# Earlier row statistics, split projections and an earlier memset in a chain of attentions and feed-forwards

### What is the reference?

```python
def _L3_xattn_ref(query, key, value, Wq, bq, Wk, bk, Wv, bv):
    q = jnp.einsum('bld,de->ble', query, Wq) + bq
    k = jnp.einsum('bld,de->ble', key, Wk) + bk
    v = jnp.einsum('bld,de->ble', value, Wv) + bv
    scores = jnp.einsum('bqe,bke->bqk', q, k)
    attn = jax.nn.softmax(scores, axis=-1)
    return jnp.einsum('bqk,bke->bqe', attn, v)

def _bitlinear(x, w):      # in _L3_ffn_ref
    return jnp.einsum('bsi,oi->bso', _act_quant(x), _weight_quant(w))
gate = jax.nn.silu(_bitlinear(x, w_gate))
up = _bitlinear(x, w_up)
return _bitlinear(gate * up, w_down)
...
x = x + _L3_xattn_ref(_layernorm(x, axis=-1), ctx_512, ctx_512, ...)
x = x + _L3_ffn_ref(_layernorm(x, axis=-1), ...)
```

### What was edited?

In the wide attention GpSimd takes the root of b+3 ahead of the low parts; TensorE projects queries before the turn and keys and values behind it; ScalarE and VectorE take the turned probabilities out ahead of the queries. In the last stage rows are normed one pair further ahead (`n_in` gets a second buffer, `up_unit` a third), and their rounding moves from odd to even tiles. In the narrow attention helper the memset of `ones` comes first on GpSimd.

```diff
@@ attention, gpsimd @@
+            pool.memset(ones[:, :], 1.0).then_inc(set_up.sem, 1)
             if returns:
                 returns.ask(pool, 0)
             root(0)
             if returns:
                 returns.ask(pool, 1)
-            pool.memset(ones[:, :], 1.0).then_inc(set_up.sem, 1)
@@ wide_attention, gpsimd @@
             for b in range(B):
+                if b + 3 < B:
+                    root(b + 3)
+                if b + 1 < B:
+                    low_v(b + 1)
                 if b + 2 < B:
                     low_kv(b + 2)
-                if b + 1 < B:
-                    low_v(b + 1)
-                if b + 3 < B:
-                    root(b + 3)
@@ scalar @@
                 weigh(b)
+                turn_out(b)
                 if b + 1 < B:
                     high(b + 1, 0)
-                turn_out(b)
-                if b + 1 < B:
                     high(b + 1, 1)
                     high_v(b + 1)
@@ tensor @@
             for b in range(B):
                 score(b)
                 if b + 2 < B:
                     flip(b + 2)
                 if b + 1 < B:
-                    project(b + 1)
+                    project_q(b + 1)
                 turn(b)
+                if b + 1 < B:
+                    project_kv(b + 1)
                 weigh(b)
@@ ternary @@
-        n_in = work.take("n_in", [P, 2, C])
+        n_in = [work.take(f"n_in{k}", [P, 2, C]) for k in range(2)]
...
-        up_unit = [[work.take(f"up_unit{k}{s}", [P, 2]) for s in range(2)] for k in range(2)]
+        up_unit = [[work.take(f"up_unit{k}{s}", [P, 2]) for s in range(3)] for k in range(2)]
@@ gpsimd @@
+            root(2)
             for n in range(NT):
-                ahead = n // 2 + 2
-                if n % 2 == 0 and ahead < pairs:
-                    root(ahead)
+                even = n % 2 == 0
+                if even and n // 2 + 3 < pairs:
+                    root(n // 2 + 3)
                 make_whole(n)
-                if n % 2 and ahead < pairs:
-                    rows_whole(ahead)
+                if even and n // 2 + 2 < pairs:
+                    rows_whole(n // 2 + 2)
@@ scalar @@
-                if n % 2 and ahead < pairs:
-                    round_rows(ahead)
-                if n % 2 == 0 and n and n // 2 + 1 < pairs:
+                if even and n // 2 + 2 < pairs:
+                    round_rows(n // 2 + 2)
+                if even and n and n // 2 + 1 < pairs:
                     flip_out(n // 2 + 1)
@@ vector @@
             def norm(p):
                 dve.wait_ge(rooted.sem, rooted.at(0, p + 1))
-                dve.wait_ge(n_whole.sem, n_whole.at(0, p))
+                dve.wait_ge(n_whole.sem, n_whole.at(0, p - 1))
...
+            statistics(2)
+            norm(2)
             for n in range(NT):
-                ahead = n // 2 + 2
+                even = n % 2 == 0
                 hide(n)
-                if n % 2 == 0 and ahead < pairs:
-                    statistics(ahead)
+                if even and n // 2 + 3 < pairs:
+                    statistics(n // 2 + 3)
                 measure(n)
                 if n == 0:
                     plant(2)
-                if n % 2 and ahead < pairs:
-                    size(ahead)
-                    units(ahead)
+                if even and n // 2 + 2 < pairs:
+                    size(n // 2 + 2)
+                    units(n // 2 + 2)
                 if n > 1:
                     store(n - 2)
-                if n % 2 == 0 and ahead < pairs:
-                    norm(ahead)
+                if not even and n // 2 + 3 < pairs:
+                    norm(n // 2 + 3)
@@ tensor @@
-                if n % 2 == 0 and n and n // 2 + 1 < pairs:
-                    flip(n // 2 + 1)
+                if n % 2 and n // 2 + 2 < pairs:
+                    flip(n // 2 + 2)
```

More of the change, by code:

```diff
@@ L3174, in flip, with project_q @@
                 last.then_inc(flipped.sem, 1)
-            def project(b):
-                ins, kvs = q_in[b % 2], kv_in[b % 2]
+            def project_q(b):
+                ins = q_in[b % 2]
                 pe.wait_ge(cut.sem, cut.at(b, 1))
@@ L3184, in project, with project_kv @@
                 last.then_inc(projected.sem, 1)
+            def project_kv(b):
+                kvs = kv_in[b % 2]
                 pe.wait_ge(kv_cut.sem, kv_cut.at(b, 1))
@@ L3227, in _ @@
             flip(1)
-            project(0)
+            project_q(0)
+            project_kv(0)
             for b in range(B):
@@ L3343, in rows_whole @@
                 pool.wait_ge(flipped.sem, flipped.at(0, p))
-                pool.tensor_scalar(n_int[:, :, :], n_in[:, :, :], ROUND, LEVELS, ALU.subtract, ALU.min
+                pool.tensor_scalar(n_int[:, :, :], n_in[p % 2][:, :, :], ROUND, LEVELS, ALU.subtract, ALU.min
                                    ).then_inc(n_whole.sem, 1)
@@ L3372, in round_rows @@
                 for i in range(2):
-                    last = act.activation(n_in[:, i, :], n_in[:, i, :], ACT.Identity, bias=up_round[:, :],
+                    last = act.activation(n_in[p % 2][:, i, :], n_in[p % 2][:, i, :], ACT.Identity, bias=up_round[:, :],
                                           scale=scale[:, i:i + 1])
@@ L3385, in bend @@
                 act.wait_ge(hid_cut.sem, hid_cut.at(0, 5 * (n - 2) + 1))
-                act.activation(bent_out[n % 2][:, :], ps_g[:, :], ACT.Silu, scale=up_unit[0][n // 2 % 2][:, n % 2:n % 2 + 1]
+                act.activation(bent_out[n % 2][:, :], ps_g[:, :], ACT.Silu, scale=up_unit[0][n // 2 % 3][:, n % 2:n % 2 + 1]
                                ).then_inc(bent.sem, 1)
@@ L3446, in norm @@
                 dve.wait_ge(rooted.sem, rooted.at(0, p + 1))
-                dve.wait_ge(n_whole.sem, n_whole.at(0, p))
+                dve.wait_ge(n_whole.sem, n_whole.at(0, p - 1))
                 for i in range(2):
-                    last = dve.tensor_scalar(n_in[:, i, :], kit.x[:, p * 2 + i, :], mean_var[:, i, 0:1],
+                    last = dve.tensor_scalar(n_in[p % 2][:, i, :], kit.x[:, p * 2 + i, :], mean_var[:, i, 0:1],
                                              rstd[:, i:i + 1], ALU.subtract, ALU.mult)
@@ L3454, in size @@
                 dve.wait_ge(normed.sem, normed.at(0, 5 * p + 1))
-                dve.tensor_reduce(most[:, :], n_in[:, :, :], AX.X, ALU.max, apply_absolute_value=True
+                dve.tensor_reduce(most[:, :], n_in[p % 2][:, :, :], AX.X, ALU.max, apply_absolute_value=True
                                   ).then_inc(normed.sem, 1)
@@ L3459, in size @@
                 dve.wait_ge(normed.sem, normed.at(0, 5 * p + 3))
+                dve.wait_ge(n_rounded.sem, n_rounded.at(0, p))
                 dve.reciprocal(scale[:, :], most[:, :]).then_inc(normed.sem, 1)
             def units(p):
-                dve.wait_ge(bent.sem, bent.at(0, 2 * (p - 1)))
+                dve.wait_ge(bent.sem, bent.at(0, 2 * (p - 2)))
                 dve.wait_ge(planted.sem, planted.at(0, 5))
-                dve.tensor_scalar(up_unit[0][p % 2][:, :], most[:, :], unit[:, 0:1], None, ALU.mult)
-                dve.tensor_scalar(up_unit[1][p % 2][:, :], most[:, :], unit[:, 1:2], None, ALU.mult
+                dve.tensor_scalar(up_unit[0][p % 3][:, :], most[:, :], unit[:, 0:1], None, ALU.mult)
+                dve.tensor_scalar(up_unit[1][p % 3][:, :], most[:, :], unit[:, 1:2], None, ALU.mult
                                   ).then_inc(normed.sem, 1)
@@ L3488, in hide @@
                 dve.wait_ge(whole.sem, whole.at(0, n - 1))
-                dve.scalar_tensor_tensor(hid[n % 2][:, :], ps_u[:, :], up_unit[1][n // 2 % 2][:, n % 2:n % 2 + 1],
+                dve.scalar_tensor_tensor(hid[n % 2][:, :], ps_u[:, :], up_unit[1][n // 2 % 3][:, n % 2:n % 2 + 1],
                                          bent_out[n % 2][:, :], ALU.mult, ALU.mult).then_inc(hid_cut.sem, 1)
```

### What does the profiler show before the change?

One profiled execution on the slowest core, in us unless ns is written; L12 is line 12 of the kernel. 1 busy time (PEld: TensorE's weight loads), 2 busy tenths in 40 slices (PEclk: granted clock), 3 DMA queues, 4 the chain that ended last, 5 costly groups with the idle time before them and its releaser, 6 DMA issues. The chain is left out here.

```text
span 2578.9 us, 49450 instructions
## 1 busy us (share of the span) xinstructions
PE 2242.0 (87%) x18724; PEld 1732.8 (67%) x18732; DVE 1740.8 (68%) x3228; ACT 1094.2 (42%) x1713; POOL 642.3 (25%) x719
## 2 busy tenths in 40 slices
PE   6999989799989988999968887999888888997666
PEld 4666679556668757999954555888845446887633
DVE  5777657566646476787747775677567776885576
ACT  3444445344435443666624442434234432222365
POOL 2334311122211153242133321001112220001156
PEclk9999989899989997999989998999899998998877
DMA  3101100000010223666311100000000000001000
GB/s 134 74 37 73 74 20 13 11 9 8 8 40 10 70 82 111 221 216 219 140 45 34 33 24 4 4 7 9 16 17 16 15 8 5 3 3 52 1 9 25
DMA packets 41906, 122.28 MB, mean 47 GB/s; under 512 B 5960, under 2 KB 21215, under 8 KB 33440
## 3 DMA queue, kind: packets, MB, share of 16 engines
q1 hardware_dynamic: 33168, 76.46, 8.5%
q0 software_dynamic: 8592, 43.85, 5.0%
HBM read 91.17 MB, written 29.10 MB: 47 GB/s over the span
## 5 line engine op out<-in xcount | busy, mean ns | idle before, releaser
L680 DVE TENSOR_REDUCE a_top<-a_ps_unit 128x4 f32<-128x1024 f32 x128 | 156.9, 1226 | 177.4 <-PE a_ps_unit L831 176.8
L549 ACT ACTIVATE b_probs<-b_ps_unit 128x1024 f32<-128x1024 f32 x128 | 131.2, 1025 | 277.1 <-PE b_ps_unit L849 276.2
L549 ACT ACTIVATE a_probs<-a_ps_unit 128x1024 f32<-128x1024 f32 x128 | 131.4, 1027 | 248.8 <-PE a_ps_unit L853 248.8
L680 DVE TENSOR_REDUCE b_top<-b_ps_unit 128x4 f32<-128x1024 f32 x128 | 156.9, 1226 | 102.5 <-PE b_ps_unit L831 102.3
L445 POOL TENSOR_TENSOR b_o_lo<-b_o_one,b_o_hi 128x256 fp32r<-128x256 f32 x64 | 46.5, 727 | 386.5 <-ACT b_o_hi L555 386.5
L849 PE MATMUL b_ps_unit<-b_qk 32*128 32x256 f32 x1024 | 92.4, 430 | 54.8 <-DVE b_top L680 37.1
L445 POOL TENSOR_TENSOR a_o_lo<-a_o_one,a_o_hi 128x256 fp32r<-128x256 f32 x64 | 47.2, 738 | 335.3 <-ACT a_o_hi L555 335.3
L849 PE MATMUL a_ps_unit<-a_qk 32*128 32x256 f32 x1024 | 92.2, 429 | 30.7 <-DVE a_top L680 18.3
L129 PE MATMUL experts_ps_h<-experts_x_t_hi,w_hi 128*128 128x256 f32 x368 | 108.4, 295 | 9.7 <-DVE experts_x_t_lo L2175 9.7
L701 DVE RECIPROCAL a_o_one<-a_ps_out 128x256 f32<-128x256 f32 x64 | 111.9, 1748 | 6.8 <-PE a_ps_out L887 5.7
L699 DVE RECIPROCAL b_o_one<-b_o_one 128x256 f32<-128x256 f32 x64 | 112.2, 1753 | 2.2
(11 more groups left out here) (539 smaller groups left out, 7577.1 us busy)
## 6 DMA issues: line engine op xcount, KB each, us to landing
regions<-a_zero SPq DMA_DIRECT2D x16, 1024.0 KB, 5.9
late_w_raw_up<-w_up SPq DMA_DIRECT2D x7, 1028.0 KB, 6.3
late_w_raw_down<-w_down SPq DMA_DIRECT2D x7, 1024.0 KB, 4.9
results<-experts_y_out SPq DMA_DIRECT2D x23, 256.0 KB, 4.2
raw<-w_f SPq DMA_DIRECT2D x32, 128.0 KB, 2.2
raw<-w_tree SPq DMA_DIRECT2D x16, 256.0 KB, 2.8
raw<-w_swiglu SPq DMA_DIRECT2D x16, 240.5 KB, 2.7
w_ternary<-w_ternary SPq DMA_DIRECT2D x1, 3072.0 KB, 11.5
```

The source lines that it names most:

```text
L549: act.activation(probs[t][:, :, :], ps_unit[:, :, S:2 * S], ACT.Exp, scale=scale).then_inc(exped.sem, 1)
L680: dve.tensor_reduce(top[:, i, :].rearrange("p (j r) -> p j r", r=32)[:, :, at_top], ps_unit[:, :, 0:S], AX.X, ALU.max).then_inc(maxed.sem, 1)
```

### How long did it take before?

| what | before |
|---|---|
| median time, us | 2573.76 |
| profiled execution: time, span, us | 2581.01, 2578.9 |
| busy share of the span | PE 87%, DVE 68%, ACT 42%, POOL 25% |
| 2370 to 2390 us (wide): PE, DVE, ACT, POOL busy of 20 us; granted clock | 14.07, 12.07, 8.08, 2.60; 0.83 |
| 2390 to 2410 us (wide) | 12.42, 10.77, 7.17, 5.21; 0.96 |
| 2510 to 2530 us (last stage) | 13.61, 14.08, 11.72, 16.28; 0.78 |
| mean of one: wide maximum, exponential, its sum's read-out | 0.685, 0.471, 0.202 us |
| mean of one: last stage, whole hidden tile, whole pair of rows, root (GpSimd) | 3.696, 1.926, 0.909 us |

### Faster or slower?

Faster: a run takes 1.1% less time than it did.

The changed kernel takes 2542.59 us (median of 4 runs, 2541.19 to 2551.34) against 2573.26 us (median of 4 runs): 30.7 us less, ratio 0.9891 with a 95% interval of 0.9871 to 0.9911, which is 23 to 33 us.

A forecast was written before the change was run, and what follows sets the result against it. The prediction took TensorE to bound the wide attention and, in the last stage, VectorE and GpSimd close together with TensorE's chain joining in. It summed 19 + 11 + 2 = 32 us to 2542 us, range 2532 to 2555 us.

The forecast's parts named there:

- Six flips of rows: Wide attention: with roots first, rows are ready when TensorE comes; six flips give back 2.8 us each, 16.8 us.
- the forecast's danger: Wide attention and last stage: denser work brings TensorE to half clock, kernel about 2580 us; slower was given 0.02.
- Seven waits ahead of the weighing of values: Wide attention: key and value products fill seven waits of 1.4 us, 9.8 us; 7.7 us return as new waits.
- Six pairs of the last stage: Last stage: ending VectorE's 2.68 us root wait could give 16 us; 11 us estimated, given VectorE, GpSimd and TensorE's chain.
- Two us at the start of the attention behind the experts: First narrow attention after the experts: flip moves 5 us forward, low context stays behind the gathers, 2 us left.

### Why the total was right and which of its terms were not

The forecast was 2542 us, the median is 2542.59 us. Its direction and its main mechanism held; three of its four terms were off and made up for each other, so that the total came out within a microsecond is luck. In what follows a flip is TensorE's transposing of two tiles of rows, a turn that of the probabilities, and an iteration of the wide attention goes from one flip to the next.

The main cause is the place of the root in GpSimd's list. With only GpSimd's order in the wide attention changed in the kernel before (the root first, then the low values, then the low keys), it took 2556.41 us against 2574.72 us, 18.3 of the 30.7 us. Before, TensorE stood 16.7 us in six waits for normed rows, because the root came behind the low parts of keys and values of the next batches, and those wait for ScalarE. GpSimd's timeline before:

```profile
2392.82 0.73 POOL L2988 TENSOR_TENSOR wide_kv_in_lo<-ctx_t,wide_kv_in_hi 128x256 fp32r<-128x256 f32 x1 [10.28 <-ACT wide_kv_in_hi L3015]
2393.51 1.26 POOL L2994 TENSOR_TENSOR wide_v_lo<-wide_v_one,wide_v_hi 128x512 fp32r<-128x512 f32 x1
2394.73 0.70 POOL L2983 TENSOR_TENSOR wide_rstd<-wide_spread,all_power 128x2 f32<-128x2 f32 x1
```

With the root first five of the six waits are gone; the Trainium skill, PSUM — Partial Sum Buffer, section "Engine vs sequencer instructions", calls the queues of ScalarE, VectorE and GpSimd strictly first in, first out. By that rule, the trace agrees: before, the root started at 2394.73 us, when the low values begun at 2393.51 us were done, 1.5 us ahead of the flip that needs its rows. With the new order it started 4.3 us ahead of its flip (2368.84 and 2373.16 us), and that flip waited for nothing. What the swap of low values and low keys does by itself was not tried.

**Six flips of rows give back 2.8 us each, 16.8 us.** The mechanism was right. The count was one too high: the rows of batch 2 are normed ahead of the loop, and their wait of 2.6 us is still there, so 14.1 us of waits went. What was missed is TensorE's clock. Before, the clock was granted at 0.91 over three iterations, with stretches at 1.2 instead of 2.4 GHz, in which products start 0.21 instead of 0.12 us apart; an iteration with such a stretch took 12.9 instead of 11.56 us. The forecast took 11.56 us for the iteration, but four of the five in its trace took 12.7 to 12.9 us. With the 2.9 us waits gone the iterations run at a clock of 1.00. By its length the wide stage gave 18.6 us with the new order alone (102.3 us, the mean of three traces, against 83.7 us): 14.1 us of waits, and the other 4.5 us fit the three or four long iterations of each trace, 1.3 us each. The windows of the kernel before and then of the one with the roots first (window, its length, busy time and instructions of PE, PEld (TensorE's loading of weights), DVE, ACT and POOL, then the granted clock, the share of DMA and GB/s):

```profile
2383.00:2421.00 38.00, 24.62 (x171) 23.29 (x172) 21.68 (x59) 13.76 (x36) 7.82 (x9) 0.91 0.01 1
```

```profile
2364.00:2399.00 35.00, 28.16 (x232) 27.22 (x231) 27.47 (x76) 18.27 (x49) 11.48 (x13) 1.00 0.01 1
```

That the clock rose because of the missing waits is read from these traces and was not tried by itself. The Trainium skill, TensorE: Matmul & The Clock Gate, section "HAM oscillation — how this bites in real kernels", describes waits between groups of matmuls that send the clock to its lower level again and again; by that, the trace agrees in the pattern, though the waits of its example are for DMA and longer than the 2.9 us here. So the forecast's danger, denser work at half clock, turned out the other way round.

**Seven waits ahead of the weighing of values are worth 9.8 us, and 7.7 us return as new waits.** The net of 2 us was too small. With the roots first, the split of the projections (queries before the turn, keys and values behind it) shortens the wide stage from 83.7 to 79.6 us, 4.1 us, and an iteration from 8.60 to 7.95 us. The one new wait is 0.17 us ahead of the turn, where 1.1 us of new ones was estimated; ahead of the weighing 0.56 us are left of 1.71 us. Alone in the kernel before, with the root still last, the split gives 3.0 us (2571.75 against 2574.72 us): it takes 10.2 us of waits from the weighing, but 3.7 us come back ahead of the flip and the turn, since the values are projected later and the late root stands behind them, and the clock over the stage was 0.86 instead of 0.89 to 0.91, so the same products took longer.

**Six pairs of the last stage could give 16 us, 11 us after the other engines' bounds.** This is the step that failed. With only the last stage changed the kernel took 2572.50 us against 2577.52 us, 5.0 us less with an interval that just reaches no change. The stage's length shows it more clearly: 125.6 us in that kernel and 126.0 us after the whole change, against 130.0 to 132.4 us in four traces that leave it unchanged. The waits for the root were five and not six, and held 13.4 us. The forecast took VectorE as the next bound, at 10.6 us per pair, and named TensorE's chain from the turned rows only as something that "joins in". That chain binds. A piece of the chain that ended last, in the kernel after the change:

```profile
2469.21 0.02 ACT ternary_bent_out L3391
2469.23 0.99 issue
2470.22 0.34 ACT ternary_hid L3397
2470.56 0.79 issue
2471.35 1.02 ACT ternary_hid_t L3403
2472.37 0.05 issue
2472.42 1.72 PE ternary_ps_y L3589 x8
2474.14 0.43 PE ternary_ps_t L3559 x4
2474.57 1.67 PE ternary_ps_g L3573 x4
2476.24 0.03 issue
2476.26 0.02 ACT ternary_bent_out L3391
```

ScalarE's list has silu, rounding and copy of the turned rows in this order; TensorE's has the down product, which waits for the copy, ahead of the next gate product, which the next silu needs. So silu 1.01, rounding 1.13, copy 1.02, down product and gate product follow each other with no overlap and with no step of VectorE among them. In the rows above, at half clock, that is 7.05 us; the tile two before, at full clock, took 5.39 us:

```profile
2460.22 1.02 ACT ternary_hid_t L3403
2461.24 0.05 issue
2461.28 1.05 PE ternary_ps_y L3589 x8
2462.33 0.22 PE ternary_ps_t L3559 x4
2462.55 0.88 PE ternary_ps_g L3573 x4
```

In every other tile ScalarE also rounds the next rows (0.98 us) and copies them out turned (0.49 us) behind its copy, and the gate product waits for that: 5.75 us. A pair at full clock thus takes 11.1 us, and with its stretch at half clock 12.0 to 12.8 us. With ScalarE's copy of the turned rows cut to an eighth the stage took 113.3 instead of 126.0 us and a pair 10.20 us. So of the 13.4 us that the waits for the root held, some 8.5 us did not come, and shortening this copy alone frees 12.7 us of the stage, part of which may be the clock's (0.84 instead of 0.79 over the stage).

**Two us at the start of the attention behind the experts.** Right: from the last copy of the experts to the first projection 23.7 us became 21.4 to 21.5 us in all three traces with the earlier memset. After the whole change the flip started 5.5 us and the projection 2.8 us earlier, 0.5 us of each being there before. With only the memset moved the kernel took 2572.69 against 2574.72 us, which can't be told from nothing.

**The sum.** By stage lengths, with the mean of all executions that leave a stage unchanged, the wide attention gave 22.7 us (103.8, 103.2 and 99.8 us against 79.6 us twice), the last stage 4.9 us and the start 2.3 us: 29.9 us, of 30.7 us measured (23 to 33 us by the interval). The forecast had 19, 11 and 2 us. The two profiled executions differ by 39.4 us because the stretch from the first projection behind the experts to the wide attention, in which nothing is changed but one memset that delays nothing, took 1025.4 us in one and 1019.4 us in the other, and the wide stage before was caught at 103.8 us, the longest of its three.

### What carries over to other kernels?

Where an engine's in-order list serves two consumers, the short step that nobody's data delays goes ahead of the long ones that wait: a root of 0.7 us behind two low parts, which themselves wait for ScalarE, cost 18 of 2574 us. Before pricing a wait that is taken away, walk the loop that is left through every engine's list, silu to copy to product to silu here, and not only the busy sums of each engine; the longest such loop is the next bound. And two traces of two kernels differ by their own spread as well: compare changed stages with several executions that leave them unchanged.

### What did the runs show of the hardware?

Identical code spread more than expected: the stretch of some 1020 us behind the experts, the same but for one memset that delays nothing, took 1019.4 to 1027.7 us in seven executions, and the unchanged wide stage 99.8, 103.2 and 103.8 us in three. In the wide stage the difference lies mainly in the start, 12.1 us up to the third flip in the shortest and 15.5 and 15.1 us in the others, and in iterations of 11.56 or of 12.9 us, without or with a stretch at half clock: three of five were long in the shortest, four of five in the others.

VectorE's norm was slower beside GpSimd's rounding of a hidden tile: its two operations take 0.73 us at the start of the narrow attention and 1.44 to 1.93 us in the four norms of the last stage (after the change) that ran beside that rounding. Beside GpSimd's rounding of rows (2446.28 to 2448.20 us) the norm at 2446.90 us still took 0.73 us. No run changed this pairing by itself. The Trainium skill, SBUF — State Buffer, section "SBUF: two separate sides", tells of a pair of ports that VectorE and GpSimd share and hold for a whole instruction; the trace agrees for the hidden tiles and not for the rows.
